# One weighted sum and one feed-forward piece behind each quad's scores, a wide form for four pieces, and one copy moved between engines

**Profile.** The page is one execution under the profiler, slowest core; times in us unless marked ns, Lnnn a source line. Parts: engine busy times, 40 slices in busy tenths (PEclk is TensorE's granted clock), DMA queues, the critical chain, the costliest instruction groups (busy, mean ns, idle before and its releaser), DMA issues.

```text
span 1398.6 us, 23927 instructions
## 1 busy us (share of the span) xinstructions
PE 1345.8 (96%) x9744; PEld 682.8 (49%) x9744; DVE 1029.0 (74%) x1576; ACT 864.0 (62%) x900; POOL 617.8 (44%) x334
## 2 busy tenths in 40 slices
PE   7999999899999999999999999999999999999979
PEld 5672222487732233377652233368772233358737
DVE  1568999778758888777867878877868788967721
ACT  4539998633458888832448888842438888853310
POOL 1118898400148778600128867810107876930010
PEclk9999999999999999999999999999999999999989
DMA  6830000000300000010030000010040000000010
GB/s 172 270 124 1 2 1 1 2 0 1 128 12 1 2 1 16 2 46 1 6 133 1 1 2 16 2 47 0 1 138 2 1 1 16 1 17 1 1 64 30
DMA packets 38554, 44.24 MB, mean 32 GB/s; under 512 B 5633, under 2 KB 35545, under 8 KB 38425
## 3 DMA queue, kind: packets, MB, share of 16 engines
q1 hardware_dynamic: 38425, 42.48, 9.3%
HBM read 28.18 MB, written 14.29 MB: 30 GB/s over the span
## 4 chain that ended last, share of the span: by engine, by line
PE 84%; ACT 5%; issue 5%; DVE 4%; POOL 2%; DMA 0%; ACTq 0%; SPq 0%; DVEq 0%
PE PS L1301 16%; PE PS L1316 13%; PE PS L1388 10%; PE PS L1425 10%; PE PS L1269 8%; PE PS L1242 8%; PE PS L1180 4%; PE PS L1411 2%; PE PS L1312 2%; ACT arena_t L532 2%; PE PS L1329 2%; PE PS L1224 2%; ACT arena_t L540 2%; PE PS L1209 1%; PE PS L1095 1%
## 5 line engine op out<-in xcount | busy, mean ns | idle before, releaser
L416 POOL TENSOR_TENSOR arena_t<-arena_t 128x1024 f32<-128x1024 f32 x256 | 556.3, 2177 | 306.1 <-DVE arena_t L891 303.5
L540 ACT ACTIVATE arena_t<-arena_t 128x2048 f32<-128x2048 f32 x256 | 487.9, 1909 | 1.3 <-POOL arena_t L416 0.6
L891 DVE TENSOR_SCALAR arena_t<-PS 128x1024 f32<-128x1024 f32 x256 | 311.0, 1215 | 18.7 <-PE PS L1301 18.6
L1301 PE MATMUL PS<-kq 18*128 18x512 f32 x2048 | 292.6, 640 | 22.5 <-ACT arena_t L532 12.6
L532 ACT ACTIVATE arena_t<-PS 128x512 f32<-128x512 f32 (+1 forms) x256 | 181.0, 707 | 133.7 <-PE PS L1301 129.6
L1316 PE MATMUL PS<-arena_t,v_aug 128*32 128x512 f32 x2048 | 253.5, 599 | 2.8 <-ACT arena_t L540 2.8
L889 DVE TENSOR_SCALAR arena_t<-PS 128x512 f32<-128x512 f32 x192 | 131.8, 686 | 95.6 <-PE PS L1301 94.3
L1301 PEld LDWEIGHTS PS<-kq 18*128 18x128 f32 x2048 | 80.7, 183 | 210.6 <-issue 117.5
L392 POOL MEMSET arena_a<- 128x3328 f32 (+1 forms) x8 | 14.7, 1834 | 306.1 <-PE PS L1425 253.3
L1425 PE MATMUL PS<-arena_m,arena_a 128*128 128x256 f32 (+1 forms) x640 | 144.8, 380 | 0.4
L1388 PE MATMUL PS<-arena_m,x_xT 128*128 128x308 f32 x512 | 141.4, 424 | 2.5 <-DVE arena_t L957 2.5
(11 more groups left out here) (118 smaller groups left out, 1240.8 us busy)
## 6 DMA issues: line engine op xcount, KB each, us to landing
arena_m<-m_cols_dram SPq DMA_DIRECT2D x4, 1232.0 KB
arena_m<-n_rows_dram SPq DMA_DIRECT2D x4, 1152.0 KB
arena_w<-in_L_ffn_W_dram SPq DMA_DIRECT2D x4, 1024.0 KB, 8.9
arena_w<-in_L_ffn_W_dram SPq DMA_DIRECT2D x4, 896.0 KB, 5.1
m_cols_dram<-kq SPq DMA_DIRECT2D x4, 616.0 KB, 6.3
n_rows_dram<-kq SPq DMA_DIRECT2D x8, 308.0 KB
m_cols_dram<-arena_t SPq DMA_DIRECT2D x4, 616.0 KB, 6.6
n_rows_dram<-arena_t SPq DMA_DIRECT2D x8, 308.0 KB
```

Source lines behind the costliest of these rows:

```text
L416: pool.tensor_tensor(zt, zt, zt, ALU.mult).then_inc(sem["z_sq_pair"], 1)
L540: act.activation(root[:, q % NBUF, :], root[:, q % NBUF, :], ACT.Sqrt, bias=-1.0).then_inc(sem["rooted"], 1)
L891: dve.tensor_scalar(root[:, q % NBUF, 2 * QW:4 * QW], PS[:, pair_bank(q):pair_bank(q) + 2, :].rearrange("p j q -> p (j q)"), 0.0, 1.0, ALU ...
L1301: mm = pe.matmul(PS[:, bank, :], kT[j * S:j * S + NF, g, kt * P:(kt + 1) * P], qT[j * S:j * S + NF, g, qh * QW:(qh + 1) * QW], start=True, ...
```

**Starting point.**

- time, median of 3 runs: 1399.27 us (1398.98 to 1400.58)
- the profiled execution: 1400.48 us, span 1398.6 us
- granted TensorE clock, mean: 0.991
- busy: PE, PEld, DVE, ACT, POOL: 1345.8 (96%), 682.8 (49%), 1029.0 (74%), 864.0 (62%), 617.8 (44%) us
- chain that ended last: PE 84%; ACT 5%; issue 5%; DVE 4%; POOL 2%
- ACT L540, root, 128x2048, x256: mean 1909 ns
- ACT L532, square, 128x512 (+1 forms), x256: mean 707 ns
- POOL L416, square of a pair, x256: mean 2177 ns
- PE idle before L1301, all batches: 22.5 us, of it 12.6 to ACT L532

**Computes.**

```
def attn(x):            # 16 heads of 16; hyperbolic distance in place of the dot product
    q, k, v = heads(x @ wq.T), heads(x @ wk.T), heads(x @ wv.T)
    qn, kn = sum(q*q), sum(k*k)
    diff = max(qn + kn - 2 q.k, 0)
    denom = max((1 - qn) * (1 - kn), 1e-6)
    attn = softmax(-arccosh(max(1 + 2 diff / denom, 1)))
    return (attn @ v) @ wo.T
def xattn(x):           # 16 heads of 64 over 77 context rows of 192
    return softmax(q k / 8) @ v @ Wo + bo
def ffn(x):             # one of 8 experts per batch row, by the mean of x
    e = argmax(mean(x) @ Wr + br)
    return relu(x @ W1[e] + b1[e]) @ W2[e] + b2[e]
x = x + attn(layernorm(x)); x = x + xattn(layernorm(x), ctx); x = x + ffn(layernorm(x))
```

**Change tried.** Behind each quad's scores from quad 4 on there is one weighted sum (of the quad four before), and one piece of the feed-forward, in quads 4 to 27 a hidden piece and in the quads from 28 on an output piece; the output tiles begin one quad earlier each. The first four hidden pieces, in quad 0, are one matmul of 128 columns each in place of four of 32. The copy of turned tile 1 goes from VectorE to ScalarE, which then has nine of the sixteen, VectorE seven. `AHEAD` names a constant that stays 4.

```diff
--- before.py
+++ after.py
@@ -181,29 +181,30 @@
         def x_piece(t, i):
             return PS[:, (4, 5, 7 if t else 4)[i], :]
 
+
+        AHEAD = 4
+
         def x_place(t):
             return PS[:, 3 if t == T - 2 else 6, 0:C]
 
 
 
-        Y_AT = (29, 33, 37, 41, 49, 57, 61)
+        Y_AT = (28, 32, 36, 40, 48, 56, 60)
         O_AT = (45, 47)
         TURN_AT = (53, 55)
         NORM_AT = 49
 
         def hidden_slots(q):
-            return ((0, 1, 2, 3), (4, 5), (6,), (7,))[q] if q < 4 else (q + 3, q + 4) if q < 28 and q % 2 else ()
+            return ((0, 1, 2, 3), (4, 5), (6,), (7,))[q] if q < 4 else (q + 4,) if q < 28 else ()
 
         def hidden_place(f):
             return PS[:, 6 if f == 1 else 7, :]
 
         def sums_behind(q, b):
-            if q >= QUADS or b == 0:
-                return (q - LAG,) if q >= LAG else ()
-            return (q - LAG, q - LAG + 1) if q >= LAG and q % 2 == 0 else ()
+            return (q - LAG,) if q >= LAG else ()
 
         def y_slots(q):
-            return [(t, q - at + i) for t, at in enumerate(Y_AT) if q in (at, at + 2) for i in range(2)]
+            return [(t, q - at) for t, at in enumerate(Y_AT) if at <= q < at + 4]
 
         def y_place(t, last):
             return PS[:, 4 + t % 2 if last else 7, 0:C]
@@ -229,7 +230,7 @@
             x_in=16, presets=2, f_stats=1, f_std=1, f_xhat=T, f_tr=TH, f_xt=TH,
             qk=TH, v=T, squares=TH, qk_out=TH, norm=TH, shrink=TH, scales=TH, v_out=T,
             nlow=1, nlowT=1, flag=1, scaled=2,
-            turned=4 * G, turn_s=2 * G, turn_v=2 * G, gmat=G, g_ready=G,
+            turned=4 * G, turn_s=2 * G + 1, turn_v=2 * G - 1, gmat=G, g_ready=G,
             scored=QUADS, squared=QUADS, z_second=by_vector(QUADS), z_pair=QUADS, z_sq_pair=QUADS,
             z_sq_second=by_vector(QUADS), rooted=QUADS, pv=QUADS,
             acc_out=HALVES, inverse=HALVES, shared=HALVES, o_ready=2 * GP - 1 + 4,
@@ -276,10 +277,14 @@
         def turn_place(n):
             return PS[:, (6, 7, 2, 3)[n % 4], :]
 
+        def turned_by_scalar(n):
+            return n == 1 or n % 2 == 0
+
         def after_turned(eng, n, b):
-            after(eng, "turn_s", (n + 1) // 2, b)
-            if n >= 2:
-                after(eng, "turn_v", n // 2, b)
+            by_scalar = sum(turned_by_scalar(i) for i in range(n))
+            after(eng, "turn_s", by_scalar, b)
+            if n > by_scalar:
+                after(eng, "turn_v", n - by_scalar, b)
 
         def pair_banks(p):
             return PS[:, 2 + 2 * (p % 2):4 + 2 * (p % 2), :]
@@ -508,7 +513,9 @@
                                    ACT.Copy).then_inc(sem["v_out"], 1)
 
             def front_turned(b):
-                for n, (w, g, half) in list(enumerate(TURNS))[0::2]:
+                for n, (w, g, half) in enumerate(TURNS):
+                    if not turned_by_scalar(n):
+                        continue
                     after(act, "turned", n + 1, b)
                     act.activation((qT, kT)[w][:, g, half * 512:(half + 1) * 512], turn_place(n), ACT.Copy
                                    ).then_inc(sem["turn_s"], 1)
@@ -728,7 +735,9 @@
                                   norms[:, :, 1, :, :].rearrange("p t g j -> p t (g j)"), -1.0, 1.0, ALU.mult, ALU.add)
 
             def front_turned(b, half):
-                for n, (w, g, _) in list(enumerate(TURNS))[half * 2 * G + 1:(half + 1) * 2 * G:2]:
+                for n, (w, g, _) in list(enumerate(TURNS))[half * 2 * G:(half + 1) * 2 * G]:
+                    if turned_by_scalar(n):
+                        continue
                     after(dve, "turned", n + 1, b)
                     dve.tensor_copy((qT, kT)[w][:, g, half * 512:(half + 1) * 512], turn_place(n)
                                     ).then_inc(sem["turn_v"], 1)
@@ -1255,7 +1264,7 @@
                         after(pe, "h_dve", 1, b)
                     elif f > 2:
                         after(pe, "h_act" if f % 2 else "h_dve", (f + 1) // 2, b)
-                hidden_part(b, s, hidden_place(s // 2), 4)
+                hidden_part(b, s, hidden_place(s // 2), 4 if s >= len(hidden_slots(0)) else 1)
 
             def hidden_done(b):
                 after(pe, "w2_in", PER["w2_in"], b)
@@ -1496,9 +1505,9 @@
                         x_turn(t - 1, range(1))
                     x_scores(t, range(3, 4))
                     if t == T - 1:
-                        x_weigh(t - 2, range(4, PT))
+                        x_weigh(t - 2, range(AHEAD, PT))
                     x_turn(t - 1, range(3) if t == T - 1 else range(1, 3))
-                    x_weigh(t - 1, range(4) if t == T - 2 else range(PT))
+                    x_weigh(t - 1, range(AHEAD) if t == T - 2 else range(PT))
                 after(pe, "shifted", T, b)
                 x_turn(T - 1)
                 if b + 1 < B:
```

**After the run.** Run time went down by 0.51%.

The kernel after takes 1392.38 us (median of 5 runs, 1391.21 to 1394.57); the kernel before, beside it, 1398.98 us (also 5 runs, 1398.74 to 1400.58). That is 6.6 us less. The ratio is 0.9949, 95% interval 0.9931 to 0.9966.

A forecast was written before the change was run, and what follows sets the result against it. TensorE was taken to bound the kernel in the quads of the second to fourth batch. The sum was 1399.3 - 2.1 (jumps) - 1.5 (turns) + 0.5 (switches) = 1396.2 us, range 1394.0 to 1399.5.

The forecast's parts named there:

- The reordering gives nothing in most quads: Quads of second to fourth batch: one sum and one piece behind each scores is the same work, 1.85 us, no gain.
- Behind long matmuls the sequencer reaches the jump with more work still queued, so the waits at two jumps go, 2.1 us: Jump into the quads: with eight long matmuls ahead, TensorE's waits of 1.13 and 1.01 us both go, saving 2.1 us.
- The second batch gains nothing at its jump: Behind that jump the next pieces took 3.69 instead of 1.85 us, read as a wait for weights swallowing any earlier start.
- The copy moved to ScalarE gives 1.5 us: At the turns TensorE waits 0.5 us four times for VectorE's copy of turn 1; three of four reach the end.
- One more switch of the array in four quads of each batch costs 0.5 us in all: Quads 45, 47, 53 and 55: one more switch, 0.1 us net for each two such quads, 0.5 over three batches.
- The other side: Quads 44, 46, 52, 54: if ScalarE's lag isn't absorbed, 12 quads lose 0.44 us each; time 1404.7 us; slower given 0.10.

**Why the prediction was wrong.**

**The main cause.** Behind quad 0, the first of the 64 quads of a batch, a branch is taken: TensorE's sequencer jumps over the code of the path that these inputs do not need. In the second to fourth batch four hidden pieces of the feed-forward stand right ahead of this jump. The change made them wide (one matmul of 128 columns each) where they had been narrow (four of 32). Most of the gain comes from these three jumps, and none that could be measured from the new order of the work. At a jump the traces show a 16 KB packet on the instruction queue, and 2.6 to 3.1 us later the first matmul behind it. Meanwhile TensorE works off what is already queued. Before, that was narrow matmuls, and the packet moved only 1.2 to 1.8 us ahead of their end, so TensorE stood for 1.37, 1.13 and 1.01 us. In the kernel after, with wide matmuls, the packet moved 3.3 to 3.4 us ahead of the end and no wait was left. The wide form alone took 4.4 us off (1395.26 us beside 1399.63), while the new order alone gave a ratio of 0.9995 (0.9983 to 1.0008). That the form of the matmuls right ahead of the jump decides is shown by one swap: of four pieces, the last two wide gave no wait and 1395.50 us, the first two wide gave 1.6 to 2.0 us of wait and 1405.44 us, with the same twenty instructions. That the wait is a fetch of code is read from the timing of the packets; no run took the jump out.

The Trainium skill, in "Runtime: NRT & Kernel Launch", section "Instruction fetch mechanics", says that branching breaks the sequential prefetch of code, and that a taken branch to a page outside the current ones has to fetch it by DMA before execution goes on. The packets here agree, with 2.6 to 3.1 us for it.

**Step by step.**

1. "The reordering gives nothing in most quads": right, and for all of them. The quads of a batch took 187.03 to 187.05 us before, 187.01 to 187.02 after, and the order alone measured a ratio of 0.9995 (0.9983 to 1.0008).

2. "Behind long matmuls the sequencer reaches the jump with more work still queued, so the waits at two jumps go, 2.1 us": right, the mechanism too. From the scores of quad 0 to the first sum the third and fourth batch took 14.40 and 14.30 us before and 13.27 both after, 2.2 us together.

3. "The second batch gains nothing at its jump, since its next pieces wait for the weights, 3.69 in place of 1.85 us": this is the step that failed. It put a gain of 1.9 to 3.3 us at nothing. The wait of 1.37 us that stood at this jump too, ahead of those pieces, was left out, and the 3.69 us were no wait for data. The windows view of the trace before (window, length, busy us of PE, PEld, DVE, ACT and POOL with instructions, then PEclk, DMA share, GB/s) shows TensorE busy throughout and its granted clock down:

```profile
390.00:397.00 7.00, 5.63 (x48) 1.49 (x48) 3.46 (x5) 1.29 (x2) 2.27 (x1) 1.00 0.02 5
397.00:399.00 2.00, 2.00 (x16) 0.66 (x16) 1.82 (x3) 0.60 (x1) 0.00 (x0) 0.63 0.00 0
399.00:401.00 2.00, 2.00 (x12) 0.34 (x10) 0.60 (x2) 0.15 (x1) 1.92 (x1) 0.52 0.00 0
401.00:403.00 2.00, 2.00 (x20) 0.40 (x22) 0.98 (x2) 1.51 (x3) 0.35 (x1) 1.00 0.00 0
```

A granted clock near 0.5 is the lower of the two levels, 1.2 in place of 2.4 GHz, and 3.69 us is 1.85 twice. A DMA that lands late would show as idle time with the DMA as releaser, as the 3.9 us ahead of the last batch's feed-forward do; there was none here, and no data moved in those 4 us. The clock was still full when the wait of 1.37 us ended at 395.99 us; in shorter windows it reads 1.00 up to 397.4, 0.50 from 397.6, and 1.00 again from 401.0, with TensorE busy throughout. After, the wait is gone, the clock stays at 1.00 in that place and the same pieces took 1.85 us. So this batch gained the most, 3.29 us (16.56 to 13.27): 1.37 of wait, 1.84 of slow clock and 0.08 of rest, where 0 had been put down. That the slow clock followed from the wait is argued and not shown by itself. It is borne out by the waits at the jumps in four traces (the kernel before, the copy alone, the order alone, and the first two pieces wide): of twelve, three were followed by one, behind waits of 1.37, 1.71 and 2.02 us, and none of the eight waits of 1.01 to 1.28 us was; one of 1.61 us was not either. In none of the nine jumps without a wait (the kernel after, all four wide, the last two wide) did it come. So it needs the wait in all that was traced, and does not come in each execution. Where it stayed away (the copy alone, the order alone) the same stretch of the second batch took 15.19 and 15.88 us, so the wide pieces' 13.27 still gain 1.9 to 2.6 us there. The traced execution of the kernel before is not the usual one in this: its mean granted clock was 0.991, while 25 of 31 timed executions of that kernel had 0.993 or more. How often the slow clock comes at this jump, and so its share in the medians, is not settled: the wide form alone gave 5.2 us by its ratio (3.5 to 6.7), and the three waits of before make 3.5 us. The Trainium skill, "TensorE: Matmul & The Clock Gate", Part 1, describes the clock as throttled by default and released by activity; the clock here, lower from 1.5 us behind the end of a wait and full again while TensorE worked on, agrees in both directions.

4. "The copy moved to ScalarE gives 1.5 us, 0.5 in three of four batches": mis-sized. With one copy of a turned tile moved from VectorE to ScalarE and nothing else, the kernel took 2.3 us less (1397.35 beside 1399.63), and each of the three stretches with turns that can be compared became 0.7 us shorter, not 0.5. With the whole change they became 0.48, 0.69 and 0.67 us shorter. The chain before, third batch, behind the wait of 0.49 us for the copy:

```profile
704.84 1.50 PE PS L1209 x12
706.34 0.11 PE PS L1205
706.45 3.49 PE PS L1209 x32
```

Twelve transposes took 1.50 us there; in stride, by the 3.49 us for 32, they take 1.31. So the transposes behind the wait cost another 0.19 us. And the second batch did not swallow its share, as the wait for weights did not exist.

5. "One more switch of the array in four quads of each batch costs 0.5 us in all" (0.1 us for each of six pairs, which is 0.6): the work came, the cost did not. In the stretch of the second batch from the matmuls with Gm (L1312 before, L1321 after) of quad 44 to those of quad 60 (windows, columns as above, before and then after) TensorE is busy 0.68 us longer, and the stretch is 0.02 us shorter, since idle time behind ScalarE, 1.0 us before and none of note after, takes it up:

```profile
527.90:575.17 47.27, 46.31 (x428) 16.33 (x432) 41.93 (x60) 40.67 (x35) 39.16 (x21) 1.00 0.04 12
```

```profile
524.57:571.82 47.25, 46.99 (x429) 15.83 (x432) 42.47 (x60) 40.63 (x35) 39.20 (x21) 1.00 0.04 12
```

6. "The other side: ScalarE's lag costs 0.44 us in each of twelve short quads": did not happen. TensorE's waits for ScalarE's squares fell from 12.6 to 9.9 us over the span, and in the stretch of step 5, where four of the short quads lie, none is left.

In the pair of traces the 8.0 us are 5.45 from quad 0 over its jump to the first weighted sum, 1.84 in three of the stretches with turns and 0.06 in the quads. The rest, 0.65, is not the change's: the first matmuls of the last feed-forward ran at a granted clock near 0.50 in both traces, 6.42 us before and 5.31 after, which is the 1.09 us of the last stretch, and the setup and the first batch were 0.44 us longer after, with the gain of one copy in them.

By the medians the gain is 6.6 us, and the forecast had 3.1. What it lacked are 1.9 to 3.3 us at the second batch's jump, 0.3 to 0.6 at the turns and the 0.5 put down for the switches; with the 3.1 that makes an estimate of 5.8 to 7.5 us.

One view misleads. The chain that ended last goes through GpSimd for 6% of the span after, 2% before. GpSimd was busy 617.8 us before and 617.9 after, and the quads became no longer; the chain only takes another of two nearly equal ways back, through the layer norm of the projected tiles, between the same two points.

**What to carry to other kernels.**

Look at every branch in the stream of the engine that bounds the kernel, and at what lies queued right ahead of it: here a few long instructions in the last place hid the fetch, and many short ones of the same total time (3.63 and 3.57 us) did not. Measure the cover by the packet on the instruction queue against the end of the queued work. And when a group of matmuls takes twice its usual time, read the granted clock of that window before naming a wait for data: a gap of 1.37 us was followed by another 1.84 us lost to the clock.

**What was not expected of the hardware.**

- At a jump it took 2.6 to 3.1 us from the packet on the instruction queue to the first matmul behind the jump, in the six jumps of the kernel before and of the one with the first two of the four pieces wide (second to fourth batch). The length of the wait varied from 1.01 to 2.02 us, by how far ahead of the end of the queued matmuls the packet moved.
- Two wide pieces ahead of two narrow ones made the waits longer than four narrow pieces did (1.6 to 2.0 against 1.0 to 1.4 us): the packet moved 1.0 to 1.1 us ahead of the end in place of 1.2 to 1.8. Why the sequencer comes to the jump later there is open.
- A wait of 1.37 us was followed by 3.69 us of matmuls at half the clock (two windows with a granted clock of 0.63 and 0.52), and waits of 1.71 and 2.02 us likewise, but one of 1.61 us was not.
- A wait of 0.49 us for a copied tile cost more than itself: the next twelve transposes took 1.50 us in place of 1.31.
